# Query and value projections on whole float32 operands; attention output gathered in one PSUM bank

**Profiler page.** How to read it: one execution, slowest core, us unless ns; L and a number is a source line. 1 busy time by engine, 2 the same in 40 slices (tenths; PEclk the granted TensorE clock), 3 DMA queues, 4 the chain that set the end, 5 groups by cost and what they waited for, 6 DMA issues and landing times.

```text
span 244.6 us, 5338 instructions; the slowest of 8 cores (237.1 to 244.6 us)
## 1 busy us (share of the span) xinstructions
PE 204.0 (83%) x2183; PEld 162.8 (67%) x2188; DVE 172.1 (70%) x286; ACT 101.1 (41%) x199; POOL 106.9 (44%) x104
## 2 busy tenths in 40 slices
PE   7668879888697978959798589799978699779894
PEld 2468657677685857838576359699867577666652
DVE  0509998997779898896977855598767228682393
ACT  2335613625445253545476312322149222423462
POOL 4033893967564555762727720287306430000000
PEclk9797999999799999988999999979999899959999
DMA  6599995992041301350000009398100000000001
GB/s 176 128 272 314 351 335 167 314 322 79 3 172 24 151 3 24 150 181 0 3 0 3 0 14 262 102 344 283 42 0 4 0 0 0 5 3 5 0 0 43
DMA packets 6327, 26.15 MB, mean 107 GB/s; under 512 B 752, under 2 KB 2752, under 8 KB 4512
## 3 DMA queue, kind: packets, MB, share of 16 engines
q1 hardware_dynamic: 5312, 23.32, 29.9%
q0 software_dynamic: 704, 2.13, 2.6%
q10 hardware_dynamic: 288, 0.37, 0.7%
HBM read 25.55 MB, written 0.26 MB: 106 GB/s over the span
## 4 chain that ended last, share of the span: by engine, by line
PE 37%; issue 14%; DVE 13%; ACT 9%; POOL 7%; DMA 5%; SPq 0%; POOLq 0%; ACTq 0%; DVEq 0%
PE banks L996 6%; PE banks L394 6%; DMA w1r<-in_w1i 5%; PE banks L494 3%; ACT w_hi L598 3%; PE banks L441 2%; PE banks L108 2%; ACT ex L632 2%; POOL w_lo L308 2%; POOL rstd L333 2%; PE banks L1356 2%; PE banks L1393 1%; POOL og L338 1%; DVE og L795 1%; PE banks L1675 1%
## 5 line engine op out<-in xcount | busy, mean ns | idle before, releaser
L308 POOL TENSOR_TENSOR w_lo<-w_lo_raw,w_hi 128x1024 fp32r<-128x1024 f32 x12 | 30.9, 2575 | 9.9 <-ACT w_hi L598 9.9
L598 ACT ACTIVATE w_hi<-w_lo_raw 128x1024 fp32r<-128x1024 f32 x26 | 26.3, 1050 | 11.3 <-DMA w_lo_raw<-in_w_slices 11.2
L719 DVE TENSOR_TENSOR w_lo<-w_lo_raw,w_hi 128x1024 fp32r<-128x1024 f32 x14 | 26.9, 1919 | 2.7 <-ACT w_hi L598 2.7
L394 PE MATMUL banks<-hs_hi,w_hi 128*128 128x256 f32 x64 | 20.2, 316 | 9.0 <-ACT v_s L590 6.8
L108 PE MATMUL banks<-zeros 128*128 128x512 bf16 x73 | 20.7, 428 | 1.6 <-POOL zeros L293 1.3
L394 PEld LDWEIGHTS banks<-hs_hi,w_hi 128*128 128x128 f32 x64 | 13.5, 210 | 11.5 <-ACT v_s L590 9.0
L394 PE MATMUL banks<-hs_hi,w_lo 128*128 128x256 f32 x64 | 19.4, 303 | 0.0
L394 PE MATMUL banks<-hs_lo,w_hi 128*128 128x256 f32 x64 | 19.3, 302 | 0.0
L318 POOL TENSOR_TENSOR turned<-turn_x1c,turn_x2s 128x512 f32<-128x512 f32 x7 | 11.0, 1569 | 17.3 <-DVE turn_x2s L737 17.3
L979 POOL DMA_INDIRECT we_own<-in_we,expert_rows x8 | 10.6, 1325 | 17.7 <-DMA w1r<-in_w1i 15.5
L494 PE MATMUL banks<-wo,ogT_s 128*128 128x256 f32 x64 | 17.2, 399 | 0.0
(11 more groups left out here) (262 smaller groups left out, 596.8 us busy)
## 6 DMA issues: line engine op xcount, KB each, us to landing
w_lo_raw<-in_w_slices SPq DMA_DIRECT2D x12, 1024.0 KB, 10.3
tern_raw<-in_w SPq DMA_DIRECT2D x3, 768.0 KB, 9.9
wo<-in_wo SPq DMA_DIRECT2D x1, 2048.0 KB, 26.1
wo<-in_att_w SPq DMA_DIRECT2D x1, 1536.0 KB
w1r<-in_w1i SPq DMA_DIRECT2D x1, 1408.0 KB, 12.4
w_lo_raw<-in_w_slices SPq DMA_DIRECT2D x2, 512.0 KB, 6.6
w2r<-in_w2i SPq DMA_DIRECT2D x1, 704.0 KB, 7.0
wo<-in_att_b SPq DMA_DIRECT2D x1, 512.0 KB
```

The lines of the kernel that those rows point to most:

```text
L308: pool.tensor_tensor(low_part(n, 1), raw(n, 1), high(n, 1).bitcast(F32), ALU.subtract).then_inc(w_low_b, 1)
L394: x = pe.matmul(banks_of(j)[half][:, p * TOK:(p + 1) * TOK], w[:, slot, at:at + P], h[:, c, :], start=(n == 0), stop=(n == len(terms) - 1))
L598: act.activation(high(n, half), raw(n, half), ACT.Copy).then_inc(w_first, 1)
L719: dve.tensor_tensor(low_part(n, half), raw(n, half), high(n, half).bitcast(F32), ALU.subtract).then_inc(w_low_a, 1)
```

**Timings so far.**

- median of 3 runs: 245.28 us (244.85 to 252.61)
- the profiled execution: 246.37 us, span of its slowest core 244.6 us
- spans of the 8 cores: 237.1 to 244.6 us
- granted TensorE clock, mean by core: 0.942 to 0.964
- busy over the span: PE 204.0, PEld 162.8, DVE 172.1, ACT 101.1, POOL 106.9 us
- attention 0: from about 8 to 144 us

**Computes.**

```python
x = x + attn0(cond0(x))          # the change acts here
x = x + ffn0(cond2_0(x))         # weights of cond2_0 are split in the same ring of slots
x = x + attn1(cond1(x))
x = x + ffn1(cond2_1(x))

def attn0(hs):                   # 16 heads of 128, 64 slots
    q, k, v, g = hs @ Wq.T, hs @ Wk.T, hs @ Wv.T, hs @ Wg.T
    q, k = rope(q), rope(k)
    s = clip(hs @ Ws1.T @ Ws2.T + bs2, -32, 32)
    es, enz = exp(s), exp(-cumlogsumexp(s))
    A = where(mask, q @ k.T * scale, 0)
    ok = enz * (A @ es)
    qv = softmax(ok)
    W2 = where(mask, (qv * enz) @ es.T, 0)
    o = rmsnorm(W2 @ v) * g_norm_weight * silu(g)
    return o @ Wo.T
```

**Change tried.** The conditioned hidden state is kept whole as well (`hs_f`), and the q half of a qk slice and the v half of a vg slice are multiplied as plain float32: one matmul instead of three, straight from the loaded slice, with no `w_high` and no `w_low`. k and gate keep three matmuls. VectorE's split of the first halves remains for the five slices of the next block, at another place in its loop. The output projection of all steps accumulates in one PSUM bank (`YS`), and two adds at the end replace one add per step; the slot scores take the free half of a bank that the pair scores use.

```diff
+MLP_FROM = ATT_SLICES - 2          # ATT_SLICES = 2 * NQ = 8
+SPLITS = [(n, 1) for n in range(LEAD)]
+for _i in range(STEPS):
+    SPLITS.append((LEAD + _i, 1))
+    if ATT_SLICES <= MLP_FROM + _i < SLICES:
+        SPLITS.append((MLP_FROM + _i, 0))
+SPLITS.append((SLICES - 1, 1))
...
-    AW, TA, TB, SC, OE, OO = [banks[:, n, :] for n in range(2, 8)]
+    AW, TA, TB, SC, YS, OO = [banks[:, n, :] for n in range(2, 8)]
+    OE = banks[:, 2, SW:2 * SW]
...
         def ready(n, kind):
-            if kind == 0 or n == FAST:
-                pe.wait_ge(w_low_a, n + 1 + (n > FAST) + kind)
+            if kind == 0:
+                pe.wait_ge(w_in[n % RING], 16 * (n // RING + 1))
+            elif n == FAST:
+                pe.wait_ge(w_low_a, 1)
             else:
                 pe.wait_ge(w_low_b, n + 1 - (n > FAST))
...
-            terms = [(c, w, h) for c in range(KD) for w, h in ((w_hi, hs_hi), (w_hi, hs_lo), (w_lo, hs_hi))]
+            pairs = ((w_hi, hs_hi), (w_hi, hs_lo), (w_lo, hs_hi)) if kind else ((w_raw, hs_f),)
+            terms = [(c, w, h) for c in range(KD) for w, h in pairs]
...
-            terms = [(c, h, w) for c in range(KD) for h, w in ((hs_hi, w_hi), (hs_lo, w_hi), (hs_hi, w_lo))]
+            pairs = ((hs_hi, w_hi), (hs_lo, w_hi), (hs_hi, w_lo)) if kind else ((hs_f, w_raw),)
+            terms = [(c, h, w) for c in range(KD) for h, w in pairs]
...
         def slot_scores(i):
             pe.wait_ge(a_mask, i + 1)
             pe.wait_ge(ok_z, i)
-            if i >= 3:
-                pe.wait_ge(y_add, i - 2)
...
         def heads_out(i, part=(0, HQ)):
             if part[0] == 0:
                 pe.wait_ge(ogT_ev, i + 1)
-                pe.wait_ge(y_add, i)
-                pe.wait_ge(ok_z, min(i + 3, STEPS))
                 pe.wait_ge(wo_in, 16)
             for h in range(*part):
-                x = pe.matmul(OE[:, SW:SW + D], ogT_s[:, i % 2, h * P:(h + 1) * P], m.wo[:, i // G * HQ + h, :],
-                              start=(h == 0), stop=(h == HQ - 1))
+                x = pe.matmul(YS[:, i % G * D:(i % G + 1) * D], ogT_s[:, i % 2, h * P:(h + 1) * P],
+                              m.wo[:, i // G * HQ + h, :], start=(i == 0 and h == 0), stop=(i == LAST and h == HQ - 1))
...
         # scalar, loop over i
             if now:
-                split(LEAD + i)
+                w_high(LEAD + i, 1)
                 square(i)
+                if ATT_SLICES <= MLP_FROM + i < SLICES:
+                    w_high(MLP_FROM + i, 0)
...
         # vector, before the loop
-        w_low(0)
...
-                w_low(1)
                 u_low()
                 clip(0)
-            if j == 1:
-                w_low(FAST)
         w_low(FAST, 1)
...
         # vector, loop over i
-            if i >= 2:
-                y_out(i - 2)
             if one:
                 mask_scores(i + 1)
-            w_low(LEAD + i)
             if one:
                 slot_max(i + 1)
...
             if one:
                 slot_sum(i + 1)
+            if ATT_SLICES <= MLP_FROM + i < SLICES:
+                w_low(MLP_FROM + i)
...
         last_norm()
-        y_out(LAST - 1)
-        w_low(SLICES - 1)
-        y_out(LAST)
+        for g in range(G):
+            y_out(g)
```

More of the change, by code:

```diff
@@ L55 @@
 SLICES = len(ORDER)
+ATT_SLICES = 2 * NQ
+MLP_FROM = ATT_SLICES - 2
[5 more added lines that the diff above has]
+SPLITS.append((SLICES - 1, 1))
 FC = 8
@@ L175, in attention0_memory @@
     s.hs_hi, s.hs_lo = sb("hs_hi", [P, KD, TOK], F32R), sb("hs_lo", [P, KD, TOK], F32R)
+    s.hs_f = sb("hs_f", [P, KD, TOK])
     s.turned = sb("turned", [P, 2, 2, 2, 2, TOK])
@@ L197, in attention0 @@
     xres, ident, w_raw, w_hi, w_lo = m.xres, m.ident, m.w_raw, m.w_hi, m.w_lo
-    hs_hi, hs_lo, turned, uT, w_s2 = s.hs_hi, s.hs_lo, s.turned, s.uT, s.w_s2
+    hs_hi, hs_lo, hs_f, turned, uT, w_s2 = s.hs_hi, s.hs_lo, s.hs_f, s.turned, s.uT, s.w_s2
     v_s, gs, es, es_hi, es_lo, enz, ok, ex = s.v_s, s.gs, s.es, s.es_hi, s.es_lo, s.enz, s.ok, s.ex
@@ L242, in attention0 @@
     ints_set = sem("ints_set")
-    act_set, SET = sem("act_set"), dict(s1_first=1, hs_first=2, s2_first=4, u_high=5, m01_in=6)
+    act_set, SET = sem("act_set"), dict(s1_first=1, hs_whole=2, hs_first=3, s2_first=5, u_high=6, m01_in=7)
     w_first, w_low_a, w_low_b = sem("w_first"), sem("w_low_a"), sem("w_low_b")
@@ L306, in low @@
                 return
-            pool.wait_ge(w_first, 2 * n + 2)
+            pool.wait_ge(w_first, SPLITS.index((n, 1)) + 1)
             pool.tensor_tensor(low_part(n, 1), raw(n, 1), high(n, 1).bitcast(F32), ALU.subtract).then_inc(w_low_b, 1)
@@ L527, in tensor @@
         warm(pe, m, OO, WARM_HS)
-        pe.wait_ge(hs_second, 1)
+        pe.wait_ge(act_set, SET["hs_whole"])
         for j in range(2):
@@ L532, in tensor @@
             if j == 0:
+                pe.wait_ge(hs_second, 1)
                 low_rank()
@@ L552, in tensor @@
             elif now:
-                warm(pe, m, OE, WARM_STEP)
+                warm(pe, m, OO, WARM_STEP)
             if now:
@@ L562, in tensor @@
                 if i < 0:
-                    warm(pe, m, OE, WARM_QK)
+                    warm(pe, m, OO, WARM_QK)
                 scores(i + 1)
                 if i < 0:
-                    warm(pe, m, OE, WARM_MASK)
+                    warm(pe, m, OO, WARM_MASK)
             if now:
@@ L598, in w_high @@
             act.activation(high(n, half), raw(n, half), ACT.Copy).then_inc(w_first, 1)
-        def split(n):
-            w_high(n, 0)
-            w_high(n, 1)
         def v_out(i):
@@ L650, in scalar @@
         act.dma_start(m.pack[:, :], a["pack"]).then_inc(pack_in, 16)
-        w_high(0, 0)
         act.wait_ge(pack_in, 16)
@@ L654, in scalar @@
         act.wait_ge(hsT_mm, 1)
-        act.activation(hs_hi[:, :, :].rearrange("p c (g r) -> p g c r", g=G),
+        act.activation(hs_f[:, :, :].rearrange("p c (g r) -> p g c r", g=G),
                        PJ[0][:, :].rearrange("p (g c r) -> p g c r", g=G, c=KD), ACT.Copy).then_inc(act_set, 1)
+        act.wait_ge(act_set, SET["hs_whole"])
+        act.activation(hs_hi[:, :, :], hs_f[:, :, :], ACT.Copy).then_inc(act_set, 1)
         w_high(0, 1)
@@ L660, in scalar @@
             act.activation(w_s2[:, h * QW:(h + 1) * QW], s2_raw[h], ACT.Copy).then_inc(act_set, 1)
-        w_high(1, 0)
         act.wait_ge(uT_mm, 1)
@@ L665, in scalar @@
         w_high(1, 1)
-        w_high(2, 0)
         s_e(0)
@@ L669, in scalar @@
         w_high(2, 1)
-        split(3)
+        w_high(3, 1)
         act.wait_ge(ints_set, INTS_SET["gn_set"])
@@ L692, in scalar @@
                 g_t(i + 1)
-        split(SLICES - 1)
+        w_high(SLICES - 1, 1)
         ogT_out(LAST)
@@ L717, in w_low @@
         def w_low(n, half=0):
-            dve.wait_ge(w_first, 2 * n + half + 1)
+            dve.wait_ge(w_first, SPLITS.index((n, half)) + 1)
             dve.tensor_tensor(low_part(n, half), raw(n, half), high(n, half).bitcast(F32), ALU.subtract).then_inc(w_low_a, 1)
-        w_low(0)
         dve.wait_ge(act_set, SET["s1_first"])
         dve.tensor_tensor(s.s1_lo[:, :, :], ws1, s.s1_hi[:, :, :].bitcast(F32), ALU.subtract).then_inc(s1_second, 1)
-        by = "p (g c r) -> p g c r"
         dve.wait_ge(act_set, SET["hs_first"])
-        dve.tensor_tensor(hs_lo[:, :, :].rearrange("p c (g r) -> p g c r", g=G), PJ[0][:, :].rearrange(by, g=G, c=KD),
-                          hs_hi[:, :, :].bitcast(F32).rearrange("p c (g r) -> p g c r", g=G),
-                          ALU.subtract).then_inc(hs_second, 1)
+        dve.tensor_tensor(hs_lo[:, :, :], hs_f[:, :, :], hs_hi[:, :, :].bitcast(F32), ALU.subtract).then_inc(hs_second, 1)
         low = slice(2 * RQ, RW)
@@ L765, in silu, with y_out @@
                                      op0=ALU.add, op1=ALU.mult).then_inc(g_silu, 1)
-        def y_out(i):
-            dve.wait_ge(y_mm, i + 1)
-            dve.tensor_tensor(xres[:, i % G, :], OE[:, SW:SW + D], xres[:, i % G, :], ALU.add).then_inc(y_add, 1)
+        def y_out(g):
+            dve.wait_ge(y_mm, STEPS)
+            dve.tensor_tensor(xres[:, g, :], YS[:, g * D:(g + 1) * D], xres[:, g, :], ALU.add).then_inc(y_add, 1)
         def gated(i):
@@ L963, in sync @@
         bias = a["att_b"].shape[0]
-        sp.wait_ge(l0.y_add, STEPS)
+        sp.wait_ge(l0.y_add, G)
         sp.dma_start(m.w2r[:, :, 0:I1], a["w2i"].rearrange("(c p) d -> p c d", p=P)).then_inc(w2_in, 16)
@@ L972, in gpsimd @@
     def gpsimd(pool):
-        pool.wait_ge(l0.y_add, STEPS)
+        pool.wait_ge(l0.y_add, G)
         pool.wait_ge(l0.ints_set, INTS_SET["ew_rows"])
@@ L1060, in tensor @@
         for g in range(G):
-            pe.wait_ge(l0.y_add, STEPS - G + g + 1)
+            pe.wait_ge(l0.y_add, g + 1)
             for c in range(KD):
@@ L1065, in tensor @@
         q.then_inc(xT_tr, 1)
-        for done, slices in zip(l0.w_low, (SLICES + 1, SLICES - 1)):
+        for done, slices in zip(l0.w_low, (SLICES - ATT_SLICES + 1, SLICES - 1)):
```

**After the run.** Change in run time: -4.8%.

The kernel became faster by 4.8%: ratio 0.9519, 95% interval 0.9433 to 0.9606, which is 11.8 us (9.7 to 13.9) of the 245.06 us median of the kernel before. The changed kernel's own median over four executions is 234.88 us (232.56 to 246.46); two of the four, 236.72 us and one of 246.46 in which four cores ran at a clock of 0.84 to 0.85, count as slow, and the ratios here leave slow executions out.

A forecast was written before the change was run, and what follows sets the result against it. Attention 0 was taken as bound by a ring of waits, VectorE and TensorE nearly full. Savings of 10, 3, 3 and 4 us less 0.4 gave 19 to 20, with 2 held back for new waits: 227 us, range 219 to 238.

The forecast's parts named there:

- The main cause: Between `am` and `ok` in attention 0, removing VectorE's 2.66 us half-slice subtraction was to save about 2 us per step.
- the ring: Attention 0's ring of waits round all engines, passing once per step from masked pair scores to `ok`.
- TensorE's share: Whole float32 q and v in attention 0: 0.84 us saved per q quarter, 0.5 per v, together about 1.3 per step.
- the loop's first three steps: Attention 0's three steps from 33 to 75 us were to save about 3.3 us each, 10.
- The next two steps: Still subtracting for the next block, later in the order, and then bounded by VectorE: 1.5 us each, 3.
- The last steps: End of attention 0's steps, with the single high part before the last square: 3 us saved.
- The start: Before the steps, VectorE busy 8.73 of 9 us loses three subtractions, but loads are at 350 GB/s: 4 us saved.
- The bank and the adds: The dropped add per step frees 0.4 us on VectorE; two adds at the end cost 0.4 us.

**Why the prediction came out at a size too large.**

The forecast was 227 us (219 to 238), about 18 us of gain; 11.8 us were measured, inside the range. In part that is luck: about 1.5 of the 11.8 us came from TensorE's clock in the loop (an estimate: eleven of 56 steps at 0.85 to 0.89 before, none after) and another 1.5 from what follows attention 0, unexplained, and the forecast had neither.

**The main cause was named rightly.** The forecast put the gain on VectorE's subtraction of a weight half slice, which stood in its program between the masking of the pair scores (`am`) and the scaling of the slot scores (`ok`), on the ring of waits that each step goes round. That is what moved the time: in the kernel before, with nothing changed but that one line moved behind the slot sum, the loop from the first to the eighth `ok` fell from 90.17 to 82.64 us, and the full change brought 82.04. With the splitting put back in its old place in the changed kernel, unread, the loop was 88.86 us again. The gap from the end of `am` to `ok`, 2.93 us in the step that the forecast read, fell to 0.89, where 0.9 was forecast. What part of this is the cleared place and what part the shorter subtraction (1.22 us where it does not run beside GpSimd's, 2.66 where it did) no run tells apart.

**The step that failed is TensorE's share.** The forecast let whole float32 operands save 0.84 us per q quarter (a quarter of a slice of q and k weights) and 0.5 per v, together 1.3 us per step "mostly on the ring". They cost instead: a q quarter went from 1.43 to 1.73 us, a v from 1.40 to 1.72. The error lay in rows of the chain of waits: four matmul records of the output projection in 0.86 us were read as four matmuls, and eight of 512 columns in 3.70 us as eight, but a whole float32 matmul leaves two records (64 on the page where the program does 32), so one of 256 columns takes 0.43 us and three split ones 0.36. The 1.70 us of a split quarter, too, was read from one that began after a wait of 0.79 us; in a full stream of matmuls it is 1.43. With q and v at the split price and no split work, the loop fell by another 1.55 us, to 80.49. The Trainium skill, FP8 and Floating Point Precision, section TensorE Precision Notes, says that true float32 takes four passes through the array; the trace comes near that, 0.43 us for one whole matmul of 256 columns against 0.119 for one split, 3.6 times.

**So the loop's first three steps gave 4.8 us and not 10.** Once `ok` came early, TensorE's own program bounded the ring: in the third step it is busy 11.84 of 11.84 us. In the kernel before it had idled up to 2.1 us per step for the bank that v leaves. The time won at `ok` could shorten the step only down to that bound, and the change had raised the bound by 0.3 us (v) to 0.9 us (v and two quarters); at the split price the third and the second step took 0.31 and 0.82 us less.

**The next two steps** were put at 1.5 us each and gave 1.8 and 1.9. The reason given, that VectorE with its moved subtraction bounds them, was wrong: VectorE is busy 9.84 and 9.82 us of their 12.57 and 12.30 on core 7, TensorE 12.51 and 12.13, and TensorE waits for nothing in either. Close below lies another bound. With q and v at the split price both steps took 12.28 us, and in each TensorE waited for `es_lo`, the low part of the exponentials, which GpSimd makes; on core 4 of that kernel:

```profile
85.27 0.39 PE L452 MATMUL banks<-es_hi,m_r 128*128 128x256 f32 x1 [0.37 <-POOL es_lo L336]
```

`es_lo` took 1.68 us there, beside VectorE's moved subtraction, instead of 0.73.

**The last steps** were to give 3 us and gave none: the last two steps changed by -0.1 and +0.4 us, and at a granted clock of 1.00 both grew, from 10.67 to 11.09 and 11.08. The subtraction left the gap there too (1.49 to 0.89 us), but behind the slot sum it runs beside GpSimd's `es_lo`, which took 1.68 us instead of 0.73, and TensorE, which had waited 0.65 us for `es_lo` in the last step, waited 1.31:

```profile
108.28 0.39 PE L452 MATMUL banks<-es_hi,m_r 128*128 128x256 f32 x1 [1.31 <-POOL es_lo L336]
```

So the collision lies on the ring. With the subtraction moved to the end of the loop body `es_lo` took 0.72 us, but the subtraction itself then took about 3.1 us beside GpSimd's, TensorE waited 1.75 us for the result behind it, and the steps grew to 12.5 us on the mean; that the collision cost just the missing gain is therefore argued and not shown.

**The start** was put at 4 us and gave 2.9. With the split work back it was 23.12 us again against 20.34, so the gain is the splitting's. ScalarE's timelines on core 7 show one part of it. Before:

```profile
17.26 1.15 ACT L660 ACTIVATE w_s<-gs 96x512 fp32r<-96x512 f32 x2 [1.31 <-DMA gs<-in_ws2b]
19.79 1.06 ACT L598 ACTIVATE w_hi<-w_lo_raw 128x1024 fp32r<-128x1024 f32 x1 [1.38 <-DMA w_lo_raw<-in_w_slices]
20.75 0.45 ACT L663 ACTIVATE uT<-banks,pack 96x256 fp32r<-96x256 f32 x1
```

After:

```profile
16.65 1.15 ACT L670 ACTIVATE w_s<-gs 96x512 fp32r<-96x512 f32 x2 [0.75 <-DMA gs<-in_ws2b]
17.71 0.45 ACT L672 ACTIVATE uT<-banks,pack 96x256 fp32r<-96x256 f32 x1
```

`uT`, which the slots need, stood behind the split of a slice that had yet to land; now it follows at once.

**The bank and the adds** were given 0.4 us on VectorE per step and a cost of 0.4 at the end. Alone they left the loop at 90.14 us and made the tail 0.9 us longer, which is the tail of the full change too (+0.8).

**What to carry to other kernels.**

Before taking work out of a full engine, ask whether its place in that engine's order is the cost: one line moved behind the instruction that others waited for took 7.5 us from the loop, where the whole change took 8.1. Count the instructions of a row against the program before dividing its time by them; where the records are twice the matmuls, the price per matmul doubles and may turn a saving into a cost. And when a wait goes away, the step can shrink no further than the fullest engine's own program, so work out that bound before adding gains up.

**What the runs showed of the hardware.**

VectorE's subtraction of a half slice (two operands and the result in SBUF, 128x1024) took 1.22 us where no large GpSimd work had begun before it and 2.66 to 3.30 us in the second to fifth step on core 0 of the kernel before, beside GpSimd's of the same size (in the third step GpSimd's ran from 72.06 to 74.44, VectorE's from 72.86 to 75.52); beside the small `es_lo`, which began later, it kept its 1.22 and `es_lo` went from 0.73 to 1.68 us. In these pairs the one that had begun kept its speed (2.38 us for GpSimd's, 1.22 for VectorE's). The Trainium skill, SBUF — State Buffer, section Who interferes with whom, says that a VectorE instruction with two SBUF inputs contends with a GpSimd instruction that reads SBUF and that the order of issue decides who blocks; the trace agrees, with 1.68 us for the GpSimd one that came second and 3.09 us for the VectorE one that did.

TensorE's clock fell after some of the waits that emptied it, and not after all. With the subtraction last, TensorE was busy for 1.25 of 3 us on core 1, and in the next 3 us the granted clock was 0.52, near the lower of its two levels, 1.2 GHz; `ok` then waited 2.13 us for the slot scores instead of 0.89. Core 1 of that kernel, by stretch (length, then busy PE, PEld, DVE, ACT, POOL, clock, DMA):

```profile
100.00:103.00 3.00, 1.25 (x38) 1.04 (x39) 2.84 (x4) 1.33 (x2) 0.47 (x1) 0.91 0.03 9
103.00:106.00 3.00, 3.00 (x33) 2.87 (x31) 0.84 (x3) 1.39 (x2) 0.00 (x0) 0.52 0.00 0
```

On core 5 of the same kernel TensorE was busy for 1.67 of 3 us in the same step, and the clock stayed at 1.00. In the kernel before, its wait of 2.02 us for v's bank in the third step was followed by a clock of 0.56 over 2.8 us on core 0, and by no fall on cores 3 and 7, where it waited as long.
